# One list of steps per engine over four attentions and their shared units, with 24 transposes at the head of TensorE's program

### Which function is being tuned?

```python
def xattn(x_norm, context, Wq, bq, Wk, bk):
    query = einsum('bnc,dc->bnd', context, Wq) + bq
    key = einsum('bnc,dc->bnd', context, Wk) + bk
    attention = softmax(einsum('bnd,bmd->bnm', query, key), axis=-1)
    return einsum('bln,bmn->blm', x_norm, attention)

def ffn(X, gate_w, router_bias, W1, W3, W2, sw1, sw3, sw2):   # 2048 rows, 8 experts, top 2
    scores = sigmoid(X @ gate_w.T)
    _, idx = top_k(scores + router_bias, 2)
    w = take_along_axis(scores, idx, axis=1); w = w / clip(sum(w), 1e-12)
    out = sum over the two chosen experts of w * ((silu(X @ W1[e]) * (X @ W3[e])) @ W2[e])
    shared = (silu(X @ sw1.T) * (X @ sw3.T)) @ sw2.T
    return out + shared

x = x + tanh(g_xattn) * xattn(layernorm(x), context, ...)
out = x + tanh(g_ffn) * ffn(layernorm(x), ...)
```

### What was edited?

The lists `PAIR_*`, `THIRD` and `FOURTH` become one list for each of TensorE, ScalarE and VectorE over all four attentions and the shared units mixed with them, and one for GpSimd. Each product of an attention is given its PSUM bank by name (`BANKS`), and TensorE waits ahead of it for the reader of what the bank held (`TAKEN_OVER`). Buffers for row sums and statistics are doubled, the second batch has its own context buffer and its own rows for the first normalisation. The low part of the first context moves from GpSimd to VectorE. The wait for the shared weights and for batch 0's turned tiles now stands in the step U. TensorE's program begins with 24 transposes of the identity, which nothing reads.

```diff
-PAIR_PE = """Q0a Q1a E0a E1a L0a L1a A0a L2a Q0b E2a A1a L3a E3a A2a Q1b A3a E0b E1b M0a L0b M1a L1b M2a A0b L2b E2b A1b
-M3a L3b E3b T0a T1a A2b A3b T2a M0b T3a M1b M2b M3b T0b T1b Q0c Q1c T2b T3b""".split()
...
-THIRD = """U0 X0 N0 N1 U1 V0 L0 L1 X1 E0 W0 U2 V1 E1 D0 X2 N2 D1 A0 W1 L2 U3 V2 E2 A1 X3 N3 D2 W2 L3 E3 U4 V3 A2 D3 X4 W3 A3
-C0 U5 V4 M0 X5 M1 W4 U6 V5 M2 X6 R0 R1 M3 W5 T0 T1 U7 V6 X7 W6 R2 R3 V7 T2 W7 T3""".split()
...
+PE_ORDER = """Q0a Q1a E0a E1a E2a E3a Q0b A0a A1a Q1b A2a A3a E0b E1b L0a E2b L1a E3b L2a L3a M0a M1a A0b A1b M2a M3a L0b L1b T0a
+A2b T1a A3b Q0c Q1c L2b L3b U0c T2a M0b M1b M2b M3b T3a X0c T0b T1b Q0d V0c Q1d T2b W0c L0c T3b U1c L1c X1c L2c L3c
+V1c U2c W1c X2c E0c V2c E1c U3c W2c X3c A0c A1c V3c U4c W3c X4c E2c V4c E3c U5c W4c X5c A2c A3c V5c E0d E1d M0c W5c
+A0d M1c A1d M2c M3c E2d U6c X6c E3d V6c T0c A2d T1c U7c W6c X7c A3d T2c V7c T3c U0d W7c X0d L0d L1d V0d U1d W0d X1d
+L2d L3d V1d U2d W1d M0d M1d M2d M3d X2d U3d V2d X3d W2d V3d U4d W3d X4d U5d V4d X5d W4d V5d U6d W5d X6d U7d V6d X7d
+W6d V7d T0d T1d W7d T2d T3d""".split()
...
+POOL_ORDER = """K0b N0a N0b S0- S1- S2- S3- K0c S4- S5- R0a S6- S7- R1a N0c K0d R0b R1b N0d R0c R1c R0d R1d""".split()
...
+WARM = 24
...
-        st = sb("st", [P, 2 * TB, 6], F32)
-        nmax = sb("nmax", [P, TB], F32)
+        st_of = [sb(f"st{k}", [P, 2 * TB, 6], F32) for k in range(2)]
+        nmax_of = [sb(f"nmax{k}", [P, TB], F32) for k in range(2)]
...
+        def run_order(order, attention):
+
+            of_batch = [attention(b) for b in range(B)]
+            for name in order:
+                of_batch["abcd".index(name[2])][name[0]](int(name[1]))
...
+                def bank_read(name):
+
+                    name += "abcd"[b]
+                    if name in freed:
+                        pe.wait_ge(reader[freed[name][0]], place_of(freed[name]))
...
+                def stage_U(q):
+                    if (b, q) == (2, 0):
+                        pe.wait_ge(s_shared, PARTS)
+                        pe.wait_ge(s_at_l, 2 * TB)
+                    if q % 2 == 0:
+                        pe.wait_ge(s_xt_l, (b - 2) * TB + (q // 2 + 1))
+                    shared_up(b * 8 + (q - 16), b, q, 0)
...
             pe.wait_ge(s_pool_c, 3)
+            for _ in range(WARM):
+                t_.transpose(bank[0][:, 0:P], ident[:, :], ident[:, :])
             pe.wait_ge(s_wqk_l, CC)
-            run_pair(PAIR_PE, attention)
-            pe.wait_ge(s_shared, PARTS)
-            for b, order in ((2, THIRD), (3, FOURTH)):
-                pe.wait_ge(s_xt_l, b * TB)
-                run_batch(order, attention(b))
+            run_order(PE_ORDER, attention)
+            pe.wait_ge(s_xt_l, TT - TB)
```

More of the change, by code:

```diff
@@ new lines @@
+L2d L3d V1d U2d W1d M0d M1d M2d M3d X2d U3d V2d X3d W2d V3d U4d W3d X4d U5d V4d X5d W4d V5d U6d W5d X6d U7d V6d X7d
+W6d V7d T0d T1d W7d T2d T3d""".split()
+ACT_ORDER = """C0a Q0a Q1a C0b E0a E1a D0a D1a Q0b A0a A1a E2a Q1b E3a D2a D3a A2a A3a N0a N1a L0a N2a L1a N3a L2a L3a C0c N0b N1b
+E0b E1b D0b D1b A0b A1b E2b E3b D2b D3b R0a R1a L0b L1b T0a A2b T1a A3b N2b Q0c N3b Q1c L2b L3b R2a R3a U0c T2a C0d
+T3a R0b R1b T0b T1b R2b V0c R3b T2b N0c L0c N1c N2c T3b U1c N3c L1c L2c L3c V1c U2c V2c E0c E1c D0c U3c D1c A0c A1c
@@ new lines @@
+V3c U4c V4c E2c Q0d E3c U5c D2c D3c Q1d A2c A3c V5c E0d E1d D0d D1d R0c R1c A0d A1d U6c E2d D2d V6c T0c T1c E3d R2c
+U7c R3c A2d D3d A3d T2c V7c T3c N0d N1d U0d L0d L1d V0d N2d N3d U1d L2d L3d V1d U2d R0d R1d U3d V2d V3d U4d U5d V4d
+V5d U6d U7d V6d V7d R2d R3d T0d T1d T2d T3d""".split()
+DVE_ORDER = """K0a Q0a B0a Q1a B1a B2a E0a E1a E2a D0a E3a D1a B3a B0b B1b B2b B3b G0a A0a A1a D2a G0b D3a Q0b Q1b A2a A3a E0b E1b
+L0a E2b L1a E3b L2a L3a D0b M0a D1b M1a A0b A1b D2b B0c D3b M2a B1c M3a L0b T0a L1b T1a A2b A3b Q0c B2c Q1c L2b L3b
@@ new lines @@
+B3c G0c U0c T2a M0b M1b B0d B1d B2d B3d M2b M3b T3a X0c T0b T1b G0d V0c T2b L0c T3b U1c L1c X1c L2c L3c V1c U2c W1c
+X2c E0c E1c V2c D0c D1c U3c X3c A0c A1c V3c U4c W3c X4c E2c V4c E3c D2c Q0d D3c U5c Q1d X5c A2c A3c V5c E0d E1d D0d
+M0c D1d W5c M1c M2c M3c A0d A1d E2d U6c X6c D2d E3d V6c T0c T1c D3d U7c A2d X7c A3d T2c V7c T3c U0d W7c X0d L0d L1d
+V0d U1d X1d L2d L3d V1d U2d W1d M0d M1d M2d M3d X2d U3d V2d X3d V3d U4d W3d X4d U5d V4d X5d V5d U6d W5d X6d U7d V6d
+X7d V7d T0d W7d T1d T2d T3d""".split()
@@ new lines @@
+POOL_ORDER = """K0b N0a N0b S0- S1- S2- S3- K0c S4- S5- R0a S6- S7- R1a N0c K0d R0b R1b N0d R0c R1c R0d R1d""".split()
+BANKS = """Q0a=4 E2a=4 A2a=4 L2a=4 M2a=4 T0a=4 T3a=4 Q1a=5 E3a=5 L1a=5 M1a=5 E0a=6 A0a=6 A3a=6 L3a=6 M3a=6 T1a=6 E1a=7 A1a=7
+L0a=7 M0a=7 T2a=7 Q0b=0 E2b=0 A3b=0 Q1b=1 E3b=1 E0b=2 A0b=2 A2b=2 E1b=3 A1b=3 M0b=4 L1b=5 L2b=5 M1b=5 T0b=5 T2b=5
+T3b=5 L3b=6 M2b=6 T1b=6 L0b=7 M3b=7 Q1c=4 L2c=5 E0c=5 A0c=5 E2c=5 A2c=5 M0c=5 M2c=5 T1c=5 T3c=5 L0c=6 L1c=6 L3c=6
+E1c=6 A1c=6 E3c=6 M1c=6 M3c=6 T2c=6 Q0c=7 A3c=7 T0c=7 Q1d=4 E1d=4 A1d=4 A2d=4 L0d=4 M0d=4 T0d=4 E2d=5 L3d=5 M3d=5
@@ new lines @@
+T3d=5 E0d=6 E3d=6 L2d=6 M2d=6 T2d=6 Q0d=7 A0d=7 A3d=7 L1d=7 M1d=7 T1d=7""".split()
+TAKEN_OVER = """E2a=Q0a E3a=Q1a A0a=E0a A1a=E1a A2a=E2a A3a=A0a L0a=A1a E2b=Q0b L1a=E3a E3b=Q1b L2a=A2a L3a=A3a M0a=L0a M1a=L1a
+A0b=E0b A1b=E1b M2a=L2a M3a=L3a L0b=M0a L1b=M1a T0a=M2a A2b=A0b T1a=M3a A3b=E2b Q0c=L0b Q1c=T0a L2b=L1b L3b=T1a
+T2a=Q0c M0b=Q1c M1b=L2b M2b=L3b M3b=T2a T3a=M0b T0b=M1b T1b=M2b Q0d=M3b Q1d=T3a T2b=T0b L0c=T1b T3b=T2b L1c=L0c
+L2c=T3b L3c=L1c E0c=L2c E1c=L3c A0c=E0c A1c=E1c E2c=A0c E3c=A1c A2c=E2c A3c=Q0d E0d=E3c E1d=Q1d M0c=A2c A0d=A3c
@@ L56 @@
+M1c=E0d A1d=E1d M2c=M0c M3c=M1c E2d=M2c E3d=M3c T0c=A0d A2d=A1d T1c=E2d A3d=T0c T2c=E3d T3c=T1c L0d=A2d L1d=A3d
+L2d=T2c L3d=T3c M0d=L0d M1d=L1d M2d=L2d M3d=L3d T0d=M0d T1d=M1d T2d=M2d T3d=M3d""".split()
 SOLO = 4 * TB
+WARM = 24
 Y0 = 2 * TB + SOLO
@@ L134, in flamingo_kernel @@
         nb2_of = [sb(f"nb2{k}", [P, TB], F32) for k in range(2)]
-        st = sb("st", [P, 2 * TB, 6], F32)
-        nmax = sb("nmax", [P, TB], F32)
-        esum = sb("esum", [P, TB], F32)
-        rsum = sb("rsum", [P, TB], F32)
+        st_of = [sb(f"st{k}", [P, 2 * TB, 6], F32) for k in range(2)]
+        nmax_of = [sb(f"nmax{k}", [P, TB], F32) for k in range(2)]
+        esum_of = [sb(f"esum{k}", [P, TB], F32) for k in range(2)]
+        rsum_of = [sb(f"rsum{k}", [P, TB], F32) for k in range(2)]
         iota_e = sb("iota_e", [P, E], F32)
@@ L144, in flamingo_kernel @@
         pad1 = sb("pad1", [P, 1], F32)
+        silu_at = place["at"]
         silu = sb("silu", [P, F], F32)
@@ L176, in flamingo_kernel @@
         assert D <= 6 * P
+        ctx_f1 = sb("ctx_f1", [P, CC * L], F32, at=xTs_at_l)
+        rows_1 = [sb(f"rows_1{k}", [P, D], F32, at=at) for k, at in enumerate((silu_at, gT_at))]
+        assert D <= 2 * F and D <= 6 * P
         attT_of = [(attT_h, attT_l), (sb("attT2_h", [P, TB, L], F32R, at=xTs_at_h), sb("attT2_l", [P, TB, L], F32R, at=xTs_at_l))]
@@ L247, in flamingo_kernel @@
         s_tanh = sem("s_tanh")
-        s_x, s_ctx = [sem(f"s_xload{b}") for b in range(B)], sem("s_ctx")
+        s_x, s_ctx = [sem(f"s_xload{b}") for b in range(B)], [sem(f"s_ctx{k}") for k in range(2)]
         s_ctx_h, s_ctx_l = sem("s_ctx_h"), sem("s_ctx_l")
@@ L278, in flamingo_kernel @@
         b_h1, b_h3, b_gT, b_y, b_xT = bank[0], bank[1], bank[2], bank[3:5], bank[5]
[L280 to L284, removed]
+        b_att = [{} for _ in range(B)]
+        for entry in BANKS:
+            b_att["abcd".index(entry[2])][entry[:2]] = bank[int(entry[4])]
+        b_G = b_att[3]["T0"]
+        freed = dict(entry.split("=") for entry in TAKEN_OVER)
         b_rank = bank[6:8]
@@ L296, in wait_alone, with ln_rows, place_of, ctx_raw @@
             eng.wait_ge(semaphore, value)
-        def run_batch(order, stages):
+        def ln_rows(b, t):
+            return rows_1[t % 2][:, :] if b == 1 else rows[:, t % 2, :]
+        def run_order(order, attention):
+            of_batch = [attention(b) for b in range(B)]
             for name in order:
[L300 to L307, removed]
+                of_batch["abcd".index(name[2])][name[0]](int(name[1]))
+        def place_of(name):
+            return "abcd".index(name[2]) * (2 if name[0] == "Q" else TB) + int(name[1]) + 1
+        def ctx_raw(b):
+            return ctx_f1 if b == 1 else ctx_f
+        def ctx_in(b):
+            return s_ctx[b == 1], 16 * (1, 1, 2, 3)[b]
         block = es.enter_context(nc.Block())
@@ L316, in load_ctx @@
             def load_ctx(b):
-                dst = ctx_f[:, :].rearrange("p (o c l) -> p o c l", o=1, c=CC)
-                sp.dma_start(dst, ctx_t[:, b:b + 1]).then_inc(s_ctx, 16)
+                dst = ctx_raw(b)[:, :].rearrange("p (o c l) -> p o c l", o=1, c=CC)
+                sp.dma_start(dst, ctx_t[:, b:b + 1]).then_inc(s_ctx[b == 1], 16)
             def load_x(b):
@@ L334, in _ @@
             sp.dma_start(wqk_f.rearrange("p (c n) -> p c n", c=CC), wqk.rearrange("(c p) n -> p c n", p=P)).then_inc(s_wqk, 16)
```

(111 more changed lines are left out.)

16 lines of the change are left out of this document (2 added, 14 removed).

### What does the profiler show before the change?

One profiled execution on the slowest core, in us unless ns is written; L12 is line 12 of the kernel. 1 busy time (PEld: TensorE's weight loads), 2 busy tenths in 40 slices (PEclk: granted clock), 3 DMA queues, 4 the chain that ended last, 5 costly groups with the idle time before them and its releaser, 6 DMA issues.

```text
span 643.8 us, 10824 instructions
## 1 busy us (share of the span) xinstructions
PE 579.6 (90%) x3226; PEld 520.9 (81%) x3227; DVE 309.2 (48%) x672; ACT 235.0 (37%) x471; POOL 180.4 (28%) x171
## 2 busy tenths in 40 slices
PE   3677879999899999998889979999999999999993
PEld 2456658988789889997888868989899898999992
DVE  2546554555444441557856334444444444444442
ACT  2564444513352131111110224444344344444451
POOL 6692110030000114100000305434434343534432
PEclk9679889999999997999898989999999999999997
DMA  8970120001200055000323253475543656343443
GB/s 290 410 268 17 50 98 1 0 1 57 75 1 2 34 172 206 2 0 1 103 104 141 65 206 67 83 216 113 165 94 66 205 96 207 68 92 69 78 87 50
DMA packets 21518, 65.29 MB, mean 101 GB/s; under 512 B 2672, under 2 KB 2928, under 8 KB 20592
## 3 DMA queue, kind: packets, MB, share of 16 engines
q0 software_dynamic: 10432, 27.46, 19.7%
q1 hardware_dynamic: 11056, 37.44, 16.0%
HBM read 46.28 MB, written 18.61 MB: 101 GB/s over the span
## 4 chain that ended last, share of the span: by engine, by line
PE 66%; DMA 12%; DVE 9%; ACT 5%; issue 4%; POOL 3%; SPq 0%; ACTq 0%; POOLq 0%; DVEq 0%
PE bank L1060 41%; PE bank L1092 18%; DMA xs<-xn_dram,row_idx 5%; DMA out<-ysb,row_idx 5%; PE bank L1082 2%; PE bank L1067 2%; PE bank L1223 2%; POOL out L532 2%; DMA raw_l<-wall 2%; ACT rows L621 1%; ACT att L608 1%; POOL ctx_l L433 1%; ACT att L603 1%; ACT ysb L690 1%; DMA att<-wqk 1%
## 5 line engine op out<-in xcount | busy, mean ns | idle before, releaser
L532 POOL DMA_INDIRECT out<-ysb,row_idx x37 | 72.1, 1949 | 153.2 <-ACT ysb L690 131.3
L1060 PE MATMUL bank<-ring_h,xT_h 128*128 x304 | 103.5, 340 | 5.0 <-issue 3.4
L1060 PE MATMUL bank<-ring_h,xT_l 128*128 x304 | 98.9, 325 | 0.0
L1060 PE MATMUL bank<-ring_l,xT_h 128*128 x304 | 98.7, 325 | 0.0
L1060 PE MATMUL bank<-ring_h,xTs_h 128*128 128x352 f32 (+2 forms) x272 | 92.1, 339 | 1.5 <-issue 1.5
L1092 PE MATMUL bank<-ring_h,gT_h 128*128 (+3 forms) x207 | 83.3, 402 | 9.1 <-DVE gT_l L741 9.1
L1060 PE MATMUL bank<-ring_h,xTs_l 128*128 128x352 f32 (+2 forms) x272 | 89.2, 328 | 0.0
L1060 PE MATMUL bank<-ring_l,xTs_h 128*128 128x352 f32 (+2 forms) x272 | 89.0, 327 | 0.0
L1092 PE MATMUL bank<-ring_l,gT_h 128*128 (+3 forms) x207 | 82.4, 398 | 0.0
L1092 PE MATMUL bank<-ring_h,gT_l 128*128 (+3 forms) x207 | 82.2, 397 | 0.0
L514 POOL DMA_INDIRECT xs<-xn_dram,row_idx x40 | 39.5, 988 | 110.5 <-DVEq L1010 98.6
(11 more groups left out here) (184 smaller groups left out, 970.4 us busy)
## 6 DMA issues: line engine op xcount, KB each, us to landing
raw_l<-wall SPq DMA_DIRECT2D x7, 2196.0 KB, 8.2
ring_h<-wall POOLq DMA_DIRECT2D x12, 549.0 KB, 6.9
raw_l<-wall SPq DMA_DIRECT2D x12, 549.0 KB, 8.5
acc<-x SPq DMA_DIRECT2D x4, 1024.0 KB, 10.3
xn_dram<-rows SPq DMA_DIRECT2D x16, 256.0 KB, 2.0
out<-acc SPq DMA_DIRECT2D x4, 1024.0 KB, 5.1
ctx_f<-ctxT SPq DMA_DIRECT2D x4, 512.0 KB, 5.8
xs<-xn_dram,row_idx POOLq DMA_INDIRECT x40, 4.1
```

The lines of the kernel that those rows point to most:

```text
L532: pool.indirect_dma_start(out, bass.IndirectOffsetOnAxis(row_idx[:, t:t + 1], 0), ysb[:, t % 2, :], None, compute_op=ALU.add).then_inc(s_a ...
L1060: o = t_.matmul(out, s, m, start=(n == 0), stop=(n == 3 * len(pairs) - 1))
```

### How fast was the old version?

| | |
|---|---|
| median of 3 runs | 646.45 us (645.99 to 647.74) |
| profiled execution: time, span | 645.61 us, 643.8 us |
| PE busy | 579.6 us (90%) |
| DVE, ACT, POOL busy | 309.2, 235.0, 180.4 us |

### What was expected?

TensorE's ordered program bounds the first 240 us: 27.3 us waits, 9.5 and 2.4 us slow clock and 1.1 us start make 40.3 us; less 22 us that stays, 18.3 us gained. Forecast 628 us, range 619 to 640 us.

### What happened to the run time?

New time over old: 0.9554, so faster.

The kernel after takes 618.35 us (median of 4 runs, 615.65 to 620.6) against 647.1 us before (median of 4, 645.99 to 648.18). The ratio is 0.9554, with a 95% interval from 0.9511 to 0.9597: 28.8 us less. The profiled execution took 618.4 us with a span of 616.6 us.

What follows compares the result with a forecast made beforehand.

Steps and rivals of the forecast that it cites:

- Bound and mechanism: First 240 us: TensorE's ordered program is the bound, with 40.3 us reachable from its waits, slow clock and start.
- The waits that would stay: TensorE keeps 14 us of waits ahead of the first shared product and 4 us after it.
- The lost clock: Slow TensorE clock costs 9.5 us from 20 to 100 us plus 2.4 us in the first twelve products; 4 us stays.
- The start: First context difference on VectorE, 1.2 us against GpSimd's 2.3 us, brings the first product 1.1 us earlier.
- The transposes: At the program's start, 24 transposes in idle time should give most of the 2.4 us lost by slow first products.
- Shared products in the waits of the first two attentions: Shared products go into the first two attentions' layer norms, where, with the softmax, nearly all 27.3 us of waits sit.
- The other side: Engines wait crosswise, or late shared weights hold the first shared product past 90 us: about 652 us; slower, chance 0.05.

### Why the prediction held in its direction and missed in its size

The main cause of the result is that TensorE stopped waiting while its work stayed the same: between its first product and the last batch's router it waited 27.3 us before and 8.6 us after. That this comes from the order of the steps, and not from the buffers, loads and transposes that came with it, is shown by a run with all of those and the old order: 648.56 us, no faster than the kernel before (ratio 1.0018). The measured gain of 28.8 us was forecast as 18.3 us, and the measured 618.35 us lie just under the range of 619 to 640 us.

- **Bound and mechanism.** The prediction held TensorE's waits, and the half clock that they bring, for all that can be gained before 242 us. This was right. The last batch's router product moved by 28.2 us and the time by 28.8 us; in the two profiles the span fell by 27.2 us, so 1.0 us was lost behind that product, where 0.5 us had been allowed for.
- **The waits that would stay: the step that failed.** The prediction left 14 us of waits ahead of the first shared product and 4 us behind it, because ScalarE and VectorE have 38 and 36 us of work to do there. The traces show 8.2 and 0.4 us. The mis-sized term is 18 us against 8.6 us, a difference of 9.4 us, and nearly the whole error of 10.5 us. From 8 to 56 us TensorE, VectorE and ScalarE were busy 39.4, 32.4 and 32.2 us, and TensorE waited in five places only: two engines busy for two thirds of the time need not make the third wait if the order gives it other work in the meantime. One engine's sum of busy times is a lower bound for the stretch, and the prediction added to it an allowance for dependences that had no row behind it.
- **The lost clock.** Forecast: 11.9 us lost before, 4 us lost after, 7.9 us gained. Measured, as what is left of the 28.2 us after waits and start: 8.0 us. TensorE's busy time over the same instructions agrees, 205.06 us before and 196.84 us after.
- **The start.** The first context's low part took VectorE 1.23 us instead of GpSimd's 2.34 us, which is the 1.1 us that was forecast. The first product came 1.5 us earlier, as the weights also landed 0.3 us earlier in that profile.
- **The transposes.** They were to give most of 2.4 us. In the profile of the kernel after the first twelve products took 4.42 us against 5.26 us, each with the distance to the next start counted in: 0.8 us. Without the transposes the kernel took 621.01 us, with intervals that overlap, so their worth in the time stays open. In the traces the router's product came 2.75 us later without them, but that pair of profiles also differs by 1.74 us in the load of the gates, which ScalarE waits for ahead of its first copy of a projection.
- **A wait that the prediction did not name.** In every kernel here ScalarE's list has that load, of 1 KB, ahead of its copies of the first projections, and it let ScalarE go on between 11.95 and 13.89 us. In the kernel after the first six products were done by 11 us, before that load let ScalarE go on at 12.02 us.
- **Shared products in the waits of the first two attentions.** This was right, and stronger than the sum had it. With the first shared unit alone moved behind the second attention's last turned tile, the kernel took 626.0 us, and TensorE waited 6.7 us between 56 and 100 us, where it had not waited at all; 2.1 us of these stand between the steps of the moved unit itself. With all mixing over that boundary taken out it took 629.48 us. The new order of the first two attentions alone gave 635.47 us, that of the last two alone 648.38 us: the gains of the halves (about 12 us and 0 us) do not add up to the whole. By the times 11.1 us, and by the traces some 9 us, hang on steps of the later attentions and one shared unit standing between steps of the earlier ones.
- **The other side.** The prediction named engines that wait crosswise, and shared weights that come late. Neither showed in the kernel after: the first shared product started at 56.07 us with no wait ahead of it.

The Trainium skill (Perfetto Trace Analysis, section Optimization Strategy) says that a kernel whose most contended engine changes over time may gain from interleaving its regimes in addition to work within each. The runs agree: before, the busiest engine from 20 to 40 us was GpSimd (18.86 us, TensorE 11.01 us) and behind 100 us TensorE; with the new order within each part, but no step of the later attentions and no shared unit between steps of the first two, the kernel took 629.48 us, and with the parts interleaved 618.35 us.

### What carries over to other kernels?

Find the work that can run late and has no one waiting for it (here shared units), and put it where the busiest engine waits for a chain of other engines: 6.3 us of it in the right place was worth about 6 us. Look also at what each list waits for ahead of its first useful step: here a load of 1 KB that stands in ScalarE's list ahead of the first projection's copy came between 11.95 and 13.89 us. What moving it would bring was not measured. When such a change is sized, count how much filler the new list puts into each wait, row by row, rather than keep a share of the waits for safety; whether such a count would have come close was not tried here. Judge an order as a whole: the halves of this one gave 12 and 0 us alone, and the whole 28.8 us.

### What did the runs show of the hardware?

After a short idle time TensorE's clock fell, and not at once. In the kernel after it worked through 24 transposes from 1.86 to 6.4 us and stood still for 1.8 us. The next two products of 512 columns ran at 2.4 GHz, with starts at 8.20, 8.51 and 8.74 us, and the eight from 8.74 us on at 1.2 GHz, 0.43 us apart, although they came without a gap:

```profile
10.00:12.00 2.00, 2.00 (x6) 1.62 (x5) 0.00 (x0) 0.00 (x0) 0.00 (x0) 0.50 1.08 391
```

The kernel with the first shared unit moved did the same, after 2.1 us of idle time. In the four other profiles with the same start (the old order, the new order of the first two or of the last two attentions alone, and both without mixing between them), where the idle time was 0.9 to 1.8 us, all twelve products ran fast. There the granted clock fell in the wait behind them: in the old order TensorE stood still from 11.2 to 16.25 us, the clock was 1.00 up to 14 us and 0.51 from 14 to 16 us, and the energies behind that wait ran 0.43 us apart. So the same head of the program gave one or the other, and a gain at the start was partly given back a few us later.

At the very start the granted clock of the profile and the pace of the products do not agree. Without the transposes the first twelve products ran 0.43 us apart, the pace of 1.2 GHz, and the granted clock reads 1.00:

```profile
10.00:12.00 2.00, 2.00 (x6) 1.57 (x5) 0.00 (x0) 0.00 (x0) 0.00 (x0) 1.00 1.06 387
```

The Trainium skill, TensorE: Matmul & The Clock Gate, section "Wait — 56ns, not 53.3ns?", gives 426.7 ns from start to start for 512 columns at the lower clock and 215.7 ns at the upper one. At the lower clock the traces agree with 0.43 us. At the upper one these products, which are of the fp32r type, start 0.233 us apart in rows where no wait stands between them, and here the measurement decides.
